# A single-core graph layer: halves of a sort's stages handed to TensorE, two projection tiles moved, expert rows loaded a block sooner

### What is the reference?

```python
xn = layernorm(x)
# graph attention: 4 heads of 64, softmax over the edges of each target row
h = (xn @ W).reshape(n, 4, 64)
e = leaky_relu((a_l * h).sum(-1)[src] + (a_r * h).sum(-1)[dst], 0.2)
gnn = segment_sum(softmax_by_segment(e, src)[:, :, None] * h[dst], src)
# linear attention: 8 heads of 64; instance norm of k and v
q, k, v = split(xn @ Wqkv.T)
mix = (q @ (norm(k).T @ norm(v)) / n) @ Wout.T + bout
x = x + gnn + mix
# mixture of 8 experts, top 1, capacity 977 rows each
t = layernorm(x); probs = softmax(t @ gate_w + gate_b)
y = (relu(rows_of_expert(t) @ w1[e] + b1[e]) @ w2[e] + b2[e]) * prob * kept
x = x + nan_to_num(y)
```

### What does the change do?

`flip` works in two halves of the columns. The last plain exchange ahead of the turn at distance 1024 (distance 1) works on banks 0 and 2, then on banks 1 and 3. TensorE transposes two banks when the first half is there and the other two after the second; for distance 1024 in the order 0, 2, 1, 3. Merges give their signal ahead of the last one too. KV_FIRST goes from 21 to 19, and one tile more is made behind turns 6 and 8. The first expert's rows and the bias `b1` are loaded by the attention block, once all rows were sent. In the last expert VectorE finishes tile j right behind its bias, not after the bias of tile j+1.

```diff
-KV_FIRST, KV_AFTER = 21, {1: 4, 3: 4, 5: 4, 6: 1, 7: 4, 8: 1, 9: 4, 10: 2, 11: 4}
+KV_FIRST, KV_AFTER = 19, {1: 4, 3: 4, 5: 4, 6: 2, 7: 4, 8: 2, 9: 4, 10: 2, 11: 4}
...
+            def half_done(ins):
+                ins.then_inc(stage_done, 1)
+                done[0] += 1
+                halfway[0] = done[0]
+
             def flip(k):
                 a, b = keys[cur[0]], keys[1 - cur[0]]
-                then(nc.vector.tensor_scalar(b[:, :], a[:, :], turn[:, k:k + 1], None, ALU.mult))
+                for part in range(2):
+                    at = slice(part * COLS // 2, (part + 1) * COLS // 2)
+                    (half_done, then)[part](nc.vector.tensor_scalar(b[:, at], a[:, at], turn[:, k:k + 1], None, ALU.mult))
                 cur[0] ^= 1
 
+            def exchange_next_ones():
+                av, bv = (keys[i][:, :].rearrange("p (x y h two) -> p x y h two", x=2, y=2, two=2)
+                          for i in (cur[0], 1 - cur[0]))
+                for part in range(2):
+                    lo, hi = av[:, :, part, :, 0], av[:, :, part, :, 1]
+                    nc.vector.tensor_tensor(bv[:, :, part, :, 0], lo, hi, ALU.min)
+                    (half_done, then)[part](nc.vector.tensor_tensor(bv[:, :, part, :, 1], lo, hi, ALU.max))
+                cur[0] ^= 1
...
-                turns.append((done[0], cur[0]))
+                order = (0, 1, 2, 3) if dist < bank else (0, 2, 1, 3)
+                turns.append((halfway[0], done[0], cur[0], order))
...
-                halvings.append([(before + q + (1 if dist < bank else 3), halves(q)[1], halves(q)[3])
+                halvings.append([(before + (q + 1 if dist < bank else 2 * q + 2), halves(q)[1], halves(q)[3])
...
                 for q in range(steps - 1):
-                    merge(q)
-                last = merge(steps - 1)
-                then(last)
+                    last = merge(q)
+                half_done(last)
+                then(merge(steps - 1))
...
-                for j in range(k - 2, -1, -1):
+                for j in range(k - 2, 0, -1):
                     exchange(1 << j)
+                if k > 1:
+                    exchange_next_ones()
                 turned_exchange(1 << (LB - 1))
...
-            for at, (count, which) in enumerate(turns):
-                pe.wait_ge(stage_done, count)
-                for q in range(4):
+            for at, (half, whole, which, order) in enumerate(turns):
+                for i, q in enumerate(order):
+                    if i % 2 == 0:
+                        pe.wait_ge(stage_done, (half, whole)[i // 2])
...
             sp.sem_inc(arrived, AHEAD)
+            sp.wait_ge(place_ok, 1)
+            sp.dma_start(m.b1_nat, b1.rearrange("e (f p) -> (e f) p", p=P)).then_inc(m.b1_in, 16)
             sp.wait_ge(m.left, 16 * (CH + 1))
             sp.wait_ge(early, 64)
+            sp.wait_ge(sent, 16 * NT)
+            first = slots[0:FULL * P, :].rearrange("(j p) d -> p j d", p=P)
+            for half in range(2):
+                tiles = slice(half * HALF, HALF if half == 0 else FULL)
+                sp.dma_start(m.rows[0][:, tiles, :], first[:, tiles, :]).then_inc(m.rows_in[half], 16)
+            sp.dma_start(m.rows[0][0:TAIL, FULL, :], slots[FULL * P:CAP, :]).then_inc(m.rows_in[1], 16)
...
                     add_bias(e, j)
-                    if j > 0:
+                    if not turn_next:
+                        finish(e, q, j)
+                    elif j > 0:
                         finish(e, q, j - 1)
-                finish(e, q, ST - 1)
+                if turn_next:
+                    finish(e, q, ST - 1)
```

More of the change, by code:

```diff
@@ L43 @@
 WEIGHTS = KC * FF + FF // P * D
+ST = -(-CAP // P)
+FULL = CAP // P
+TAIL = CAP - FULL * P
+HALF = 4
 DB = 13
@@ L564, in _ @@
             done = [0]
+            halfway = [0]
             cur = m.cur
@@ L650, in _ @@
             fin = keys[cur[0]]
-            turns.append((done[0], cur[0]))
+            turns.append((halfway[0], done[0], cur[0], (0, 2, 1, 3)))
             then(nc.vector.tensor_reduce(last_int[:, :].bitcast(F32), fin[:, :].rearrange("p (g e) -> p g e", e=GT * P),
@@ L659, in _ @@
             for q in range(2):
-                dve.wait_ge(turned, 4 * (len(turns) - 1) + q + 1)
+                dve.wait_ge(turned, 4 * (len(turns) - 1) + 2 * q + 1)
                 last = nc.vector.tensor_copy(code_v[:, 4 * q:4 * q + 4, :].bitcast(F32),
@@ L769, in _ @@
             for q in range(2, 4):
-                act.wait_ge(turned, 4 * (len(turns) - 1) + q + 1)
+                act.wait_ge(turned, 4 * (len(turns) - 1) + 2 * q - 2)
                 nc.scalar.activation(code_v[:, 4 * q:4 * q + 4, :].bitcast(F32),
@@ L867, in _, with attention_and_route @@
             last.then_inc(turned, 1)
-def attention_and_route(nc, m, x, bout, gate_w, gate_b, w1, w2, slots, out):
+def attention_and_route(nc, m, x, bout, gate_w, gate_b, w1, b1, w2, slots, out):
     ctx = ExitStack()
@@ L1446, in load_expert, with experts @@
     sp.dma_start(m.w2_sb[q][:, :, :], w2[ds(e, 1), :, :].rearrange("e (f p) d -> p (e f) d", p=P)).then_inc(loaded, 16)
-def experts(nc, m, slots, w1, b1, w2, b2, out):
+def experts(nc, m, slots, w1, w2, b2, out):
     ctx = ExitStack()
@@ L1457, in experts @@
         sb = lambda n, s, d=F32: ctx.enter_context(nc.sbuf_tensor(n, s, d))
-        ST = -(-CAP // P)
-        FULL = CAP // P
-        TAIL = CAP - FULL * P
         FT = FF // P
@@ L1463, in experts @@
         halves = [(0, 512), (512, CAP - 512)]
-        b_in, b2_in, b_turned, b_ok, early = (sem(f"f_{n}") for n in ("bin", "b2in", "bturn", "bok", "early"))
-        HALF = 4
+        b2_in, b_turned, b_ok = (sem(f"f_{n}") for n in ("b2in", "bturn", "bok"))
         loaded = [sem(f"f_load{q}") for q in range(2)]
@@ L1469, in experts @@
                                                        ("turn", "turnok", "mid", "midok", "y", "yout"))
-        b1_nat = sb("f_b1n", [EXPERTS * FT, P])
         b1_t = sb("f_b1t", [P, EXPERTS * FT])
         FMAX = 3.4028234e38
-        rows_at = 2 * WEIGHTS
-        rows = [m.xt_all[:, rows_at + q * ST * SLOT:rows_at + (q + 1) * ST * SLOT].rearrange("p (j d) -> p j d", d=SLOT)
-                for q in range(2)]
+        rows = m.rows
         node = [r.bitcast(I32)[:, :, SLOT_NODE:SLOT_NODE + 1] for r in rows]
@@ L1505, in _ @@
                 sp.sem_inc(free[q], PRIME)
[L1506 to L1513, removed]
+                sp.sem_inc(loaded[q], 32 if q else 64)
             load_rows(1, 1)
@@ L1589, in expert @@
                     last.then_inc(y_ok, 1)
-            pe.wait_ge(b_in, 16)
-            nc.tensor.transpose(m.ps[2][:, 0:EXPERTS * FT], b1_nat[:, :],
+            pe.wait_ge(m.b1_in, 16)
+            nc.tensor.transpose(m.ps[2][:, 0:EXPERTS * FT], m.b1_nat,
                                 m.ident[0:EXPERTS * FT, 0:EXPERTS * FT]).then_inc(b_turned, 1)
@@ L1624, in _ @@
                 if j % HALF == 0:
-                    act.wait_ge(*((early, 16) if j == 0 else (loaded[0], 64)))
+                    act.wait_ge(m.rows_in[j // HALF], 16 * (j // HALF + 1))
                 normalize(0, 0, j)
@@ L1755, in __init__ @@
         self.landed = [ctx.enter_context(nc.semaphore(f"landed{r}")) for r in range(RING)]
+        self.b1_in = ctx.enter_context(nc.semaphore("b1_in"))
+        self.rows_in = [ctx.enter_context(nc.semaphore(f"rows_in{i}")) for i in range(2)]
         self.held = ctx.enter_context(nc.semaphore("held"))
@@ L1785, in gps_layer @@
                 m.w2_sb = [part(q * WEIGHTS + KC * FF, FF // P * D).rearrange("p (f d) -> p f d", d=D) for q in range(2)]
-                attention_and_route(nc, m, x, bout, gate_w, gate_b, w1, w2, slots, out)
-            experts(nc, m, slots, w1, b1, w2, b2, out)
+                rows_at = 2 * WEIGHTS
+                m.rows = [part(rows_at + q * ST * SLOT, ST * SLOT).rearrange("p (j d) -> p j d", d=SLOT) for q in range(2)]
+                m.b1_nat = m.zeros[0:EXPERTS * FF // P, 0:P]
+                attention_and_route(nc, m, x, bout, gate_w, gate_b, w1, b1, w2, slots, out)
+            experts(nc, m, slots, w1, w2, b2, out)
 _INS = ["x", "src", "dst", "L0_gnn_W", "L0_gnn_a_l", "L0_gnn_a_r", "L0_mix_Wqkv", "L0_mix_Wout", "L0_mix_bout",
```

### Where does the old version spend its time?

The page is one execution under the profiler, slowest core; times in us unless marked ns, Lnnn a source line. Parts: engine busy times, 40 slices in busy tenths (PEclk is TensorE's granted clock), DMA queues, the critical chain, the costliest instruction groups (busy, mean ns, idle before and its releaser), DMA issues. The chain is left out here.

```text
span 3086.3 us, 45626 instructions
## 1 busy us (share of the span) xinstructions
PE 2407.3 (78%) x11793; PEld 1814.3 (59%) x11794; DVE 2004.7 (65%) x3946; ACT 862.3 (28%) x3319; POOL 1902.2 (62%) x1905
## 2 busy tenths in 40 slices
PE   6786576687777778787787877877777874999998
PEld 4434344466566666666666665666666763666575
DVE  7997888666666666666666665656788872244244
ACT  5575454111111111111111111111232321333332
POOL 1396664677777777777777777777777774111111
PEclk9899888698888888888888888888898985999999
DMA  4720000344444444444444444443444553112210
GB/s 161 203 52 1 1 1 1 89 110 112 110 111 110 110 111 110 112 110 110 112 110 111 110 112 110 110 112 108 117 115 115 150 147 100 49 52 83 66 54 7
DMA packets 140117, 291.46 MB, mean 94 GB/s; under 512 B 30012, under 2 KB 84430, under 8 KB 139880
## 3 DMA queue, kind: packets, MB, share of 16 engines
q0 software_dynamic: 80816, 219.53, 26.1%
q1 hardware_dynamic: 43184, 53.73, 5.7%
q10 hardware_dynamic: 16008, 17.00, 1.7%
HBM read 251.75 MB, written 35.58 MB: 93 GB/s over the span
## 5 line engine op out<-in xcount | busy, mean ns | idle before, releaser
L976 POOL DMA_INDIRECT ring<-node_table,dst_of x1560 | 1488.6, 954 | 479.0 <-issue 448.8
L1359 PE MATMUL ps<-e_msgsb,e_hotsb 128*128 128x260 f32 x3904 | 1040.2, 426 | 4.2 <-DVE e_msgsb L1058 0.4
L1359 PEld LDWEIGHTS ps<-e_msgsb,e_hotsb 128*128 128x128 f32 x3904 | 824.2, 217 | 166.6 <-DVE e_msgsb L1058 20.7
L1058 DVE TENSOR_TENSOR e_msgsb<-ring,ps 128x1024 f32<-128x1024 f32 x490 | 574.3, 1213 | 2.8 <-ACT ps L1216 2.8
L1216 ACT ACTIVATE ps<-e_rawsb 128x32 f32<-128x32 f32 x245 | 49.2, 201 | 1431.7 <-DVE e_rawsb L1045 1431.7
L1037 DVE TENSOR_REDUCE e_vals<-ps 128x64 f32<-128x192 f32 x245 | 86.9, 355 | 541.3 <-SPq L960 520.7
L1348 PE MATMUL ps<-src_parts,e_hottr 128*128 x1960 | 88.4, 175 | 380.7 <-ACT e_hottr L1208 380.1
L1337 PE MATMUL ps<-ident,e_hotsb 128*128 128x128 f32 x1968 | 331.3, 323 | 36.9 <-DVE e_hotsb L1027 17.2
L1348 PEld LDWEIGHTS ps<-src_parts,e_hottr 128*128 128x128 bf16 x1960 | 73.2, 97 | 449.3 <-issue 438.9
L1539 POOL DMA_INDIRECT out_x<-acc,xt_all x64 | 64.9, 1014 | 417.5 <-DVE acc L1683 416.3
L1337 PEld LDWEIGHTS ps<-ident,e_hotsb 128*128 128x128 f32 x1968 | 260.6, 164 | 53.6 <-DVE e_hotsb L1014 32.0
(11 more groups left out here) (228 smaller groups left out, 2464.8 us busy)
## 6 DMA issues: line engine op xcount, KB each, us to landing
ring<-node_table,dst_of POOLq DMA_INDIRECT x1568
xt_all<-in_L_ffn_w SPq DMA_DIRECT2D x12, 1024.0 KB
expert_slots<-blank SPq DMA_DIRECT2D x1, 7930.0 KB
acc<-zeros SPq DMA_DIRECT2D x1, 6500.0 KB
node_table<-ring SPq DMA_DIRECT2D x7, 910.0 KB, 4.2
xt_all<-expert_slots SPq DMA_DIRECT2D x7, 910.0 KB
m_xn<-in_x ACTq DMA_DIRECT2D x48, 128.0 KB
acc<-in_x SPq DMA_DIRECT2D x6, 896.0 KB, 10.9
```

What stands on the lines that cost most here:

```text
L976: nc.gpsimd.indirect_dma_start(out=rows[:, at:at + ROW], out_offset=None, in_=m.table, in_offset=bass.IndirectOffsetOnAxis(ap=m.dst_of[:, ...
L1058: nc.vector.tensor_tensor(msg[:, buf, t, 0:D].rearrange("p t (h d) -> p t h d", h=HEADS), part[:, t, 0:D].rearrange("p t (h d) -> p t h d" ...
L1359: ins = nc.tensor.matmul(ps_out[buf][:, 0:ROW], hot[:, hot_buf, t * P:(t + 1) * P], msg[:, buf, t, :], start=t == 0, stop=t == GT - 1)
```

### How long did it take before?

| what | value |
|---|---|
| median of 3 runs | 3093.36 us (3089.38 to 3094.21) |
| the profiled execution's own time | 3088.01 us |
| its span | 3086.3 us |
| mean granted TensorE clock | 0.887 |
| busy: PE, DVE, ACT, POOL | 78%, 65%, 28%, 62% |
| DVE waiting in the turned merges, 100 to 640 us | 43.2 us |

### Did it help?

The kernel now needs 0.64% less time.

| | before | after |
|---|---|---|
| median | 3093.55 us (3089.38 to 3096.74, 5 runs) | 3073.85 us (3070.05 to 3077.97, 5 runs) |
| ratio to before | | 0.9936, 95% interval 0.9924 to 0.9947 |
| profiled span | 3086.3 us | 3070.3 us |
| mean granted TensorE clock | 0.887 | 0.889 |
| busy DVE | 2004.7 us | 2010.5 us |

A forecast was written before the change was run, and what follows sets the result against it. VectorE was taken to bound the sort, with its waits for turned merges to be won. Gains of 13 + 4 + 1 + 2 + 1 = 21 us, nothing changing in the attention, gave 3072 us, range 3063 to 3084.

The forecast's parts named there:

- What bounds the stage: In the sort VectorE is the limit, nearly always busy; what it waits for is the turned merges, 41.9 us over fourteen waits.
- Distance 1024: Sort's seven turns at this distance: two banks instead of three, started early; 2 us in six turns, 0.8 in one, 13 us.
- Smaller distances: Sort's other seven turns: each gains half a flip, 0.64 us, less about 0.1 for an instruction more; 4 us.
- The moved tiles: Two tiles fewer before the first turn give back 5.5 us; 4 lost behind turn 6, 1 behind turn 8; net 0.5 to 1.
- tile 21: The sort's wait of 7.3 us was thought to be the first turn, held up by this tile; a usual wait is 1.7.
- the added work: In the sort's turns at smaller distances, an instruction more per cut flip costs about 0.1 us.
- The attention's end: ScalarE's wait of 1.78 us for the rows goes, and the bias load ahead of it too; 2 us gained.
- The kernel's end: The last tile's finish begins sooner, but each tile's weighing is waited for; 1 us gained.

### Why was the prediction right in its sum, and where its terms were off?

The forecast was 3072 us, with 3063 to 3084 as its range and "faster" at 0.90; the kernel went from 3093.55 to 3073.85 us. The main cause is that TensorE starts a turn of the sort (its transposes of the four banks of keys) when half of VectorE's operation ahead of it is done. With every other part of the change in place and only this start put back to the end of the whole operation, the kernel took 3087.14 us, 13.3 more; the stretch of the sort with turns went from 283.27 to 296.14 us, and VectorE's waits for the turned merges from 21.4 to 34.5.

- **What bounds the stage.** The forecast said that VectorE is the limit in the sort and that only its waits for turned merges can be won there, 41.9 us. It held: the waits fell by 20.5 us. What came after the sort took the same time in the two profiles (2053.20 and 2053.35 us from the sort's reduce to the last scatter), but so close an agreement is luck: the same code took up to 2059.80 us there in the profiles of other variants.
- **Distance 1024: 13 us forecast.** Six turns were to gain 2 us each, since two banks instead of three stand ahead of the first merge and they start 1.2 us early. Where no tile is in the way it was nearly so: 3.62 us before, 1.40 + 0.35 after. The first of the seven, which has no exchange ahead and was put at 0.8, gained 1.4 (3.62 to 1.84 + 0.35) in the changed kernel with the old tile counts (21 tiles ahead of the first turn, one behind turns 6 and 8). The term was still 2 us too high: with the old tile counts all seven went from 24.4 to 13.4 us, 11 less, since a turn gained some 1.8 and the one of k = 6 had only 2.33 to lose. It had so little because TensorE ran that turn of the kernel before on its higher clock: 1.97 us for 16 transposes at a granted clock of 1.00, where the other six took 3.4 to 3.7 us at 0.50 to 0.56. The forecast took one price, 0.9 us a bank, for all. With the tiles moved they stand at 14.2.
- **The bank order.** With the banks back in the order 0, 1, 2, 3 the first merge waited 2.76 us in place of 1.40 + 0.35, and the sort's stretch was 3.3 us longer. With the order 0, 2, 1, 3 kept and the early start taken away this turn waited 2.76 + 0.35. So of the 1.87 us that this turn won, 1.36 hang on the early start and 1.01 on the order; the two overlap, since the order 0, 1, 2, 3 also lets only one bank start early.
- **Smaller distances: half a flip, 0.64 us, less 0.1.** The wait went from 1.7 to 1.05, the 0.65 of half a flip. The 0.1 for the cut held where nothing disturbs the flip: over seven turns the time that VectorE spends from a flip's start to the next instruction, its waits taken off, went from 9.0 to 9.9 us, 0.13 a flip, with the old bank order, where each cut flip took 1.42 us against 1.28 in one piece. In the changed kernel it was 10.6, because the flip of k = 1 took 2.08 us, next to a multiplication of GpSimd that ran from 245.95 to 247.65. The Trainium skill (VectorE: DVE Perf Modes, Mode 2×_2P) says that float32 `tensor_scalar` between SBUF tensors can read through both ports and `tensor_tensor` cannot; the trace agrees, with 1.28 us for a flip of 2048 columns and 1.22 for a minimum of 1024. This is why half a flip buys 0.64 us and half an exchange 1.2.
- **The moved tiles: 0.5 to 1 us net forecast.** The reading that the single wait of 7.3 us was tile 21 was right: with the old tile counts put back into the changed kernel it came back as 6.90, where 1.05 stands with the tiles moved. The losses were put at 4 and 1 us and measured as 3.0 and 0.9. The forecast took 6.5 us for a tile, read where GpSimd's work sets the pace; the two tiles behind turn 6 were 5.2 us apart (ScalarE's first copies at 370.98 and 376.18). Two other turns, those of k = 1 and k = 6, had waits shorter by 1.0 and 1.3 that the forecast did not have; TensorE ran them at a granted clock of 0.92 and 1.00 in place of 0.55 and 0.53. It makes 4.3 us of waits in all. The stretch gained 2.6 us by the move; the medians (3074.43 with the old counts) cannot show it.
- **A term that was mis-sized: the added work.** The forecast counted 0.1 us for each cut flip and nothing for the cut exchanges, 0.7 in all. VectorE's time in the sort without its waits went from 256.9 to 261.8 us, 4.9 more: 1.6 at the flips, 1.5 at the six cut exchanges (24 operations of 0.66 us, 15.9, where six pairs of 2.40 stood, 14.4), 0.8 at the merges, and 1.1 at the whole exchanges. Of the merges' part 0.5 is at k = 1: they now follow ScalarE's copies 0.85 us apart, where behind the late tile all copies were there and they ran 0.66 apart, so this is waiting in pieces too short to be counted. The whole exchanges are where VectorE meets GpSimd, and their part changed sign from one variant to the other (with the old tile counts they took 2.0 us less than in the changed kernel, 0.9 less than before). So 20.5 us of waits became 15.5 us of time.
- **The attention's end: 2 us forecast, 3.7 measured**, and 3.7 again with these loads alone added to the kernel before (9.76 us against 13.48 from the last scatter to the first normalized row), which took 3089.92 us in all. The step that failed: the forecast took the 1.78 us of waiting for the rows and put the bias at next to nothing; the bias load ahead of it was 2.0 us more, and the loads in the attention block did not delay the opening of the expert block, 8.9 us behind the last scatter in both.
- **The kernel's end: 1 us forecast, none measured.** Once the last tile's bias is added, its store now leaves 1.6 us sooner (4.47 against 6.03), but the bias itself comes 1.8 us later: a tile occupies VectorE for 3.69 us, weighing included, and TensorE makes one in 3.45, so over the seven steps between the eight tiles the last falls behind by seven times 0.24, 1.7 us. Six profiles give 468.3 and 468.9 us for the expert stage with the old order, 468.6 to 469.5 with the new. The forecast named the wait for the weighing and sized it too low, as it did not set the time per tile against TensorE's.

So terms that were too high (the added work left out, 4 us; distance 1024, 2; the end, 1) met terms that were too low (the waits won by the moved tiles, 3.5; the loads, 1.7), and the sum of 21 us stood beside a measured 19.7. That it came so close is in part luck, since errors of about 7 and 5 us cancelled; the mechanism of its largest term is shown. The parts measured between fixed instructions, 15.5 + 3.7 - 0.3, give 18.9.

### What carries over to other kernels?

Where two engines hand a large tile back and forth, look at the wait of the one that bounds the stage and ask what the first piece of the other's work really needs: here half of an operation in front, and banks turned in the order in which the merges want them, took the wait from 3.6 to 1.8 us per turn. Put a price on the cut itself, by the rows of the shorter form (0.66 us for 512 columns against 1.2 for 1024): with what else VectorE's work grew it took back 4.9 of the 20.5 us of waits won. Reordering a pipelined tail so that the last item is short can lose at every item before it: compare the new time per item with the period of the engine that feeds it, 3.69 against 3.45 us here.

### What did the runs show of the hardware?

A minimum or maximum of VectorE stretches from 1.22 to 1.95 or 2.06 us when it starts while GpSimd multiplies two SBUF tensors. That multiplication takes 1.70 us when a whole minimum or maximum, with both inputs in SBUF, starts before it, and 1.04 when VectorE is idle or in a merge, which has one input in PSUM. The timeline of the kernel after:

```profile
438.46 1.22 DVE L166 TENSOR_TENSOR keys<-keys 128x1024 f32<-128x1024 f32 x1
438.88 1.70 POOL L534 TENSOR_TENSOR k_ks<-ring,k_scalesb 128x512 f32<-128x512 f32 x1
439.60 2.06 DVE L167 TENSOR_TENSOR keys<-keys 128x1024 f32<-128x1024 f32 x1
```

The Trainium skill (SBUF — State Buffer, Who interferes with whom) states that a VectorE instruction with two SBUF inputs contends with a GpSimd instruction that reads SBUF, and that the order of issue decides which of two engines blocks. This trace agrees: the 0.66 us that GpSimd takes longer lies within VectorE's 438.46 to 439.68, and the 0.84 that VectorE then takes longer, counted from 439.60, ends within 0.15 us of GpSimd's end at 440.58. Such a stretch to 1.95 or 2.06 us happens 18 times in the sort before and 18 times after (after, two more reach 1.47), so it is part of what each exchange costs there, and moving tiles moves it to other exchanges.

TensorE's turn of 16 transposes has two lengths by its granted clock. In the kernel before, six of the seven at distance 1024 took 3.4 to 3.7 us at 0.50 to 0.56, and the one of k = 6 took 1.97 us at 1.00:

```profile
485.02 1.97 PE L849 MATMUL ps<-ident,keys 128*128 128x128 f32 x16 [2.77 <-DVE keys L161]
```

VectorE's first merge waited 2.33 us there and 3.61 to 3.97 at the others. TensorE had been idle for 2.77 us in front of this turn, and for 3.68 to 6.06 us in front of the others.

The time from the span's start to the first turns differed by up to 3.8 us between executions (242.97 to 246.78) although none of the edits acts on the engines there, except for the cut of the very first flip. This stretch makes 2.8 of the 3.7 us between the 16.0 us that the one profile of each kernel gives and the 19.7 of the medians. The time from the sort's end to the last scatter varied more, from 2053.35 to 2059.80 us with the same code. What makes these stretches vary stays open.
